# Products with values one slot later, and in one tile width for both layers

## The chip, the cores and the metric

The kernel runs on one core of a Trainium2 chip. The metric is the time of one execution on the device in microseconds (us), as the median of several runs. The page and the trace come from one profiled execution.

The names of the engines: PE is TensorE (PEld its weight loads, which overlap its matmuls), DVE is VectorE, ACT is ScalarE, POOL is GpSimd, SP is SyncE, which here only issues DMAs.

## The reference

Sixteen graphs of 512 tokens with 256 features go through two attention layers with a residual each. `adj` is a 512 x 512 boolean matrix per graph.

```python
h = jnp.maximum(_layernorm(x), 0.0)
x = x + layer0(h, adj)        # 4 heads of 64; adj is what may be attended
h = jnp.maximum(_layernorm(x), 0.0)
x = x + layer1(h, adj)        # 8 heads of 32; adj is what may NOT be attended

# layer 0, per head
sim = where(adj, q @ k.T * 64**-0.5, -max)
out = softmax(sim) @ v;  return concat(out) @ Wo + bo

# layer 1, per head
m = embs @ map_w.T + map_b;  n = m_head / norm(m_head)
cos_adj = (n @ n.T) * ~sm > 0.1
p = softmax(where(sm, -1e10, q @ k.T / sqrt(32))) * keep     # q, k from m
a = cos_adj * p
out = relu((a @ sem_h) @ gcn_W.T / (a.sum(-1) + 1))          # sem_h from embs
```

## The kernel before

**Units.** Attention is cut into units: one head, one tile of 128 query rows, all 512 keys. A layer 0 unit is called X, a layer 1 unit Y. A step is a chunk (half of the features) and a query tile, 8 steps in all; in each there are two X units and four Y units. `Plan` (L115) lays them out in bodies. Body k works on layer 0 of graph k+1 and on layer 1 of graph k-1, in 8 steps of six slots, in the order Y0 Y1 X0 X1 Y2 Y3 (`PATTERN`), so 48 slots. Bodies 1 to 14 have both layers. Bodies -2, -1 and 0 at the start are shorter (`HEAD_SLOTS`), with X units or none; bodies 15 and 16 have Y units alone.

**What a unit goes through.** PE makes its scores (`scores`; L478 for X, both heads of a pair in X0's slot, L485 for Y). DVE adds the mask and takes the minimum (`mask_and_max`, L643), ACT takes the exponential and its sum (`exp`, L775). For X, DVE inverts the sum (L651) and POOL scales the row by it (L952). For Y, PE makes the cosines two slots later (`cosines`, L490) and DVE drops what lies under the threshold (`select`, L655). Five slots behind the scores, PE transposes the four 128 x 128 blocks of the unit (`turn_weights`, through the helper at L444) into one of two PSUM banks, and ACT copies them to `prob_t` (`copy_turned`, L784). A turn waits until ACT has copied the unit two before it, as there are two banks.

**Products with values.** For each step, `times_values` multiplies the turned probabilities of all six units with the values: L516 for X, whose head is 64 columns wide, and L522 for Y, with 32 columns. Both write one work bank; ACT copies it to `o_t` (L797). This task is called `pv`, and its slot is the step's last slot plus `LAG_PV`. It waits for `turn_copied` of the step's last unit, Y3.

**Fills.** Everything else that PE does is a fill, which `FILLS` (for the heads `HEAD_FILLS`) puts in a slot by hand: an entry is (task, graph ahead of the body, part, slot). `h0_turn` and `h1_turn` transpose the normalised input, `q0`, `k0`, `v0`, `q1`, `k1`, `mv` are projections (L464), `n_turn` transposes the scaled m, `out_proj` is L600, and `finish` transposes layer 1's output back. Each fill and each `pv` takes the next of two work banks (`take_work`), so it waits until the fill two before it has been emptied. ACT or DVE empties them (`empty`); for `out_proj` DVE adds into `x_kept` (L714), for `finish` it scales (L724) and adds (L727). POOL splits what ACT left in `stage` into a high and a low part (`take_parts`, L899, L901). `STEPS_AT` does the same by hand for the other work of DVE and POOL: layer norm statistics, masks, norms (POOL's power at L929).

**Order within a slot.** Every engine walks the same slots in order and does what is its own there. PE: scores, cosines of two slots ago, turn of five slots ago, fills. DVE: mask and minimum, selection or inverse of two slots ago, emptying, steps. ACT: copy of the turn of five slots ago, exponential, emptying. POOL: scaling of two slots ago, parts, steps. An engine whose next instruction waits does nothing behind it.

Of the kernel before, what the change touches and what calls it, by code (L numbers as in the profile page):

```python
# [13 lines left out]
P = 128  # L14
# [16 lines left out]
TURN_RING = 9  # L31
WORK_BANKS = 2
SCORE_BANKS = 4

LAG_COS, LAG_SELECT, LAG_TURN, LAG_PV = 2, 2, 5, 6

FILLS = (
# [5 lines left out]
)  # L44

# [12 lines left out]
)  # L59

FOLD_GCN, FOLD_GCN_B, FOLD_Q, FOLD_K, FOLD_QK_B = range(5)
# [4 lines left out]
    -1: (("v0", 0, 0, 3), ("v0", 0, 1, 4), ("fold", 0, FOLD_GCN, 6), ("fold_bias", 0, FOLD_GCN_B, 7),  # L66
         ("fold", 0, FOLD_Q, 8), ("fold", 0, FOLD_K, 9), ("h0_turn", 1, 0, 11), ("h0_turn", 1, 1, 12), ("q0", 1, 0, 14),
         ("k0", 1, 0, 15)),
    0: (("q0", 1, 1, 1), ("out_proj", 0, 0, 2), ("k0", 1, 1, 4), ("out_proj", 0, 1, 6), ("v0", 1, 0, 6), ("v0", 1, 1, 7),
        ("fold_bias", 0, FOLD_QK_B, 8), ("h1_turn", 0, 0, 10), ("h1_turn", 0, 1, 10),  # L70
# [14 lines left out]
        ("m_square", 0, 0, 12), ("m_square", 0, 1, 13), ("m_sums", 0, 0, 14), ("m_norms", 0, 0, 14), ("n_scale", 0, 0, 15),  # L85
        ("m_square", 0, 2, 14), ("m_square", 0, 3, 15), ("m_sums", 0, 1, 16), ("m_norms", 0, 1, 16), ("n_scale", 0, 1, 17),
# [126 lines left out]
def attention_layers(nc, x, adj, wq, wk, wv, wo, bo, map_w, map_rows, map_b, map_b_cols,  # L213
                     qk_b, q_w, k_w, gcn_w, gcn_b, gcn_head_w, out):
    graphs, tokens, dim = x.shape
    QT = tokens // P
    DC = dim // P
    H0, H1 = 4, 8
    D0, D1 = dim // H0, dim // H1
# [11 lines left out]
    with ctx:  # L231
        def sb(name, shape, dt=F32):
            return ctx.enter_context(nc.sbuf_tensor(name, shape, dt))
# [36 lines left out]
        v0 = sb("v0_sb", [P, QT, dim])  # L270
# [8 lines left out]
        mask0, mask1 = sb("mask0_sb", [P, QT, tokens], BF16), sb("mask1_sb", [P, QT, tokens], BF16)  # L279
        prob = sb("prob", [P, PROB_RING, tokens])  # L280
        prob_t = sb("prob_t", [P, TURN_RING, QT, P])
# [42 lines left out]
        def wait_out(eng, task, g, part):  # L324

            engine, count = plan.out[task, g, part]
            eng.wait_ge(bank_emptied[engine], count)
# [114 lines left out]
        def _(pe):  # L442
# [62 lines left out]
            def times_values(dst, k, step):  # L505

                xs = [plan.of["X", k + 1, step, j] for j in range(HC0)] if ("X", k + 1, step, 0) in plan.of else []
                ys = [plan.of["Y", k - 1, step, j] for j in range(HC1)] if ("Y", k - 1, step, 0) in plan.of else []
                pe.wait_ge(turn_copied, max(u.n for u in xs + ys) + 1)
                if step == 0 and xs:  # L510
                    wait_out(pe, "v0", k + 1, 1)
                if step == 0 and ys:
                    wait_out(pe, "mv", k - 1, QT - 1)
                for c in range(QT):
                    for u in xs:
                        last = nc.tensor.matmul(dst[D0 * u.j:D0 * u.j + D0, 0:P],  # L516
                                                v0[:, c, u.head * D0:(u.head + 1) * D0],
                                                prob_t[:, u.n % TURN_RING, c, :], start=c == 0, stop=c == QT - 1,
                                                skip_group_check=True)
                for c in range(QT):  # L520
                    for u in ys:
                        last = nc.tensor.matmul(dst[D1 * u.j:D1 * u.j + D1, P:2 * P],  # L522
                                                v1[u.graph % 2][:, c, u.head * D1:(u.head + 1) * D1],
                                                prob_t[:, u.n % TURN_RING, c, :], start=c == 0, stop=c == QT - 1,
                                                skip_group_check=True)
                return last
# [52 lines left out]
            def fill(key):  # L579
                task, g, part = key  # L580
                dst = take_work(key)
                if task == "pv":
                    last = times_values(dst, g, part)
                elif task in ("fold", "fold_bias"):
                    last = fold(dst, part)
                else:
                    await_operands(task, g, part)
# [30 lines left out]
            for k, s, a in plan.walk():  # L618
                u = plan.unit_at[a]
                if u and not (u.kind == "X" and u.j == 1):  # L620
                    scores(u)
                u = plan.lagged(a, LAG_COS)
                if u and u.kind == "Y":
                    cosines(u)
                u = plan.lagged(a, LAG_TURN)
# [377 lines left out]
```

## Time and profile before

| what | value |
| --- | --- |
| median of 3 runs | 1612.59 us (1612.59 to 1613.86) |
| profiled execution, its own time | 1612.88 us |
| its span | 1611.1 us |
| PE busy | 1500.3 us, 93% |
| ACT busy | 1142.9 us, 71% |
| DVE busy | 1093.5 us, 68% |
| POOL busy | 987.6 us, 61% |
| mean granted clock of TensorE | 0.995 of full speed |

Busy time of an engine is the sum of its rows without overlaps. In a timeline row the first number is the start in us from the span's start, the second the time from the first start to the last end of the rows merged; a matmul's row includes its way through the array, so rows in a stream overlap, and the distance between starts tells what one costs. A float32 matmul of the program leaves two records. The profiled execution's own time is 0.3 us above the median.

### The profile page before, as it was taken

The numbers are of one execution on the slowest core, as the hardware profiler recorded it, in microseconds if no ns is written. First come the engines' busy times: TensorE is split into PE (matmuls) and PEld (weight loads), VectorE is DVE, ScalarE is ACT, GpSimd is POOL, SyncE is SP. The second block draws the span as 40 slices with busy tenths as digits, with TensorE's granted clock in tenths as the row PEclk, the third lists the DMA queues.
The fourth block names the chain that finished last, engine by engine and source line by source line (L and its number), as shares of the span: only waits on it lengthen the run. The fifth ranks groups of instructions, "written<-read, shape, count | busy, mean of one in ns | idle before, by whom it ended". The sixth has DMA issues, their size and how long they took to land.

```text
span 1611.1 us, 39743 instructions
## 1 busy us (share of the span) xinstructions
PE 1500.3 (93%) x13612; PEld 1176.1 (73%) x13612; DVE 1093.5 (68%) x3423; ACT 1142.9 (71%) x2696; POOL 987.6 (61%) x1298
## 2 busy tenths in 40 slices
PE   6987999999999999999999999999999999999898
PEld 4765777777777777777777777777777777777665
DVE  5635766667676676766667676676766667676787
ACT  3544776777777777776777777777777777777687
POOL 3566674847668575674847668475674847664520
PEclk9998999999999999999999999999999999999999
DMA  4004323243212433233232212333233232212350
GB/s 131 15 14 183 109 116 105 107 145 118 107 54 106 145 119 119 79 119 105 106 145 107 118 54 106 144 119 119 77 118 104 111 145 113 112 34 114 116 221 17
DMA packets 88949, 172.99 MB, mean 107 GB/s; under 512 B 12464, under 2 KB 55984, under 8 KB 88752
## 3 DMA queue, kind: packets, MB, share of 16 engines
q1 hardware_dynamic: 88752, 170.46, 28.6%
q8 instruction: 112, 1.84, 0.5%
q14 instruction: 85, 0.70, 0.1%
HBM read 27.81 MB, written 8.39 MB: 22 GB/s over the span
## 4 chain that ended last, share of the span: by engine, by line
PE 68%; ACT 12%; POOL 9%; issue 7%; DVE 2%; DMA 0%; POOLq 0%; DVEq 0%; ACTq 0%
PE turn L444 15%; PE work L464 14%; PE score L478 9%; PE work L516 6%; PE score L490 6%; ACT prob L775 6%; PE work L522 6%; PE score L485 5%; PE work L600 4%; ACT prob_t L784 3%; POOL inv_norm L929 3%; PE work L444 3%; POOL parts L901 2%; POOL prob L952 1%; POOL parts L899 1%
## 5 line engine op out<-in xcount | busy, mean ns | idle before, releaser
L643 DVE CUSTOM_DVE_ANT_0 prob<-score,mask_sb 128x512 f32<-128x512 f32 x768 | 524.2, 685 | 386.9 <-PE score L485 295.3
L784 ACT COPY prob_t<-turn 128x512 f32<-128x512 f32 x768 | 447.1, 583 | 290.9 <-PE turn L444 288.7
L775 ACT ACTIVATE prob<-prob,row_min 128x512 f32<-128x512 f32 x768 | 559.7, 729 | 99.0 <-DVE row_min L643 96.6
L444 PE MATMUL turn<-ident,prob 128*128 128x128 f32 x3072 | 464.3, 274 | 26.6 <-POOL prob L952 18.2
L444 PEld LDWEIGHTS turn<-ident,prob 128*128 128x128 f32 x3072 | 373.4, 140 | 124.6 <-POOL prob L952 30.6
L655 DVE SCALAR_TENSOR_TENSOR prob<-score,prob 128x512 f32<-128x512 f32 x512 | 349.9, 686 | 5.3 <-PE score L490 3.0
L952 POOL TENSOR_SCALAR prob<-prob,sum 128x512 f32<-128x512 f32 x256 | 176.7, 692 | 101.3 <-DVE sum L651 92.9
L485 PE MATMUL score<-stacks 128*128 128x512 f32 x512 | 237.6, 464 | 1.1 <-DVE row_min L643 1.0
L490 PE MATMUL score<-stacks 128*128 128x512 f32 x512 | 220.1, 435 | 0.5
L516 PE MATMUL work<-prob_t,v_sb 128*64 128x128 f32 x2048 | 140.9, 279 | 47.9 <-ACT prob_t L784 28.2
L516 PEld LDWEIGHTS work<-prob_t,v_sb 128*64 128x64 f32 x2048 | 112.0, 137 | 77.0 <-ACT stage L816 33.4
L478 PE MATMUL score<-k_parts,q_parts 64*128 64x512 f32 x1024 | 153.3, 418 | 0.7 <-DVE k_parts L710 0.7
L775 ACT ACTIVATION_READ_ACCUMULATOR prob<-prob,row_min 128x1 f32 x768 | 149.3, 194 | 0.0
L522 PE MATMUL work<-prob_t,tok_v 128*32 128x128 f32 x4096 | 138.4, 276 | 1.0 <-ACT prob_t L784 0.8
L490 PEld LDWEIGHTS score<-stacks 128*128 128x128 f32 x512 | 96.4, 189 | 48.4 <-issue 40.7
L522 PEld LDWEIGHTS work<-prob_t,tok_v 128*32 128x32 f32 x4096 | 104.2, 109 | 23.4 <-issue 23.1
L478 PEld LDWEIGHTS score<-k_parts,q_parts 64*128 64x128 f32 x1024 | 87.2, 185 | 46.4 <-issue 34.8
L485 PEld LDWEIGHTS score<-stacks 128*128 128x128 f32 x512 | 96.5, 189 | 29.4 <-issue 22.4
L852 POOL TENSOR_SCALAR minus_mean<-mean_var 128x2 f32<-128x2 f32 x64 | 12.2, 190 | 164.6 <-DVE mean_var L673 164.5
L464 PE MATMUL work<-h_high,q_w 128*128 128x512 f32 x256 | 97.8, 423 | 5.0 <-DVE h_low L707 4.3
L464 PE MATMUL work<-h_high,k_w 128*128 128x512 f32 x256 | 96.2, 416 | 0.1
L929 POOL TENSOR_TENSOR inv_norm<-norm,minus_half 128x16 f32<-128x16 f32 x32 | 93.7, 2928 | 2.7
(107 smaller groups left out, 2211.7 us busy)
## 6 DMA issues: line engine op xcount, KB each, us to landing
stacks<-parts SPq DMA_DIRECT2D x384, 256.0 KB, 2.5
stacks<-parts SPq DMA_DIRECT2D x256, 128.0 KB, 2.2
tok<-x_dram SPq DMA_DIRECT2D x16, 512.0 KB, 3.9
adj_raw<-adj_dram SPq DMA_DIRECT2D x32, 256.0 KB, 4.6
x_kept<-x_dram SPq DMA_DIRECT2D x16, 512.0 KB, 4.2
out_dram<-x_kept SPq DMA_DIRECT2D x16, 512.0 KB, 2.9
tok_v<-wq_dram SPq DMA_DIRECT2D x1, 256.0 KB, 4.6
tok_v<-wk_dram SPq DMA_DIRECT2D x1, 256.0 KB, 4.8
```

Of the source, the lines that this page charges most:

```text
L444: return nc.tensor.transpose(dst, src, ident[:, :])
L464: made = nc.tensor.matmul(dst, stat[a], mov[b], start=first and n == 0, stop=last and n == 2)
L478: made = nc.tensor.matmul(dst[:, :], q0_parts[rows, u.chunk, a, q], k0_parts[rows, u.chunk, b, :], start=n == 0, stop=n == 3)
L485: nc.tensor.matmul(banks[0][:, :], stacks[:, u.chunk, u.j, STACK_Q, q], stacks[:, u.chunk, u.j, STACK_K, :], start=True, stop=True).then_i ...
L490: nc.tensor.matmul(dst[:, :], stacks[:, u.chunk, u.j, STACK_NS, u.tile * P:(u.tile + 1) * P], stacks[:, u.chunk, u.j, STACK_NM, :], start= ...
L516: last = nc.tensor.matmul(dst[D0 * u.j:D0 * u.j + D0, 0:P], v0[:, c, u.head * D0:(u.head + 1) * D0], prob_t[:, u.n % TURN_RING, c, :], sta ...
L522: last = nc.tensor.matmul(dst[D1 * u.j:D1 * u.j + D1, P:2 * P], v1[u.graph % 2][:, c, u.head * D1:(u.head + 1) * D1], prob_t[:, u.n % TURN ...
L643: nc.vector.tensor_tensor_reduce(out=prob[:, r, :], in0=score_bank[plan.score_ring[u.n] % SCORE_BANKS][:, :], in1=(mask0, mask1)[layer][:, ...
L655: nc.vector.scalar_tensor_tensor(out=prob[:, r, :], in0=score_bank[plan.cos_ring[u.nth] % SCORE_BANKS][:, :], scalar=COS_MIN, in1=prob[:, ...
L775: nc.scalar.activation(prob[:, r, :], prob[:, r, :], ACT.Exp, bias=row_min[:, r:r + 1], scale=-1.0, accum_out=total).then_inc(exped, 1)
L784: nc.scalar.copy(prob_t[:, u.n % TURN_RING].rearrange("p c q -> p (c q)"), turn_bank[u.n % 2][:, :]).then_inc(turn_copied, 1)
L952: nc.gpsimd.tensor_scalar(prob[:, r, :], prob[:, r, :], sum0[:, col:col + 1], 1.0, ALU.mult, ALU.mult).then_inc(normed, 1)
```

## The change

`LAG_PV` is 7 and not 6, so each `pv` stands one slot later: in slots 0, 6, ..., 42 of a body (step s of body k in slot 6s + 12) and no more in 5, 11, ..., 47. In `FILLS`, `v0` part 0 moves from slot 5 to 6, `k1` part 0 from 24 to 23 and part 1 from 30 to 29, `finish` of the body before from 31 to 32, `out_proj` part 0 from 43 to 44; layer 1's statistics and normalisation move from 44 to 45. Body 0's tables move in like manner. In `times_values`, an X head's 64 columns are made as two products of 32 columns.

```diff
-LAG_COS, LAG_SELECT, LAG_TURN, LAG_PV = 2, 2, 5, 6
+LAG_COS, LAG_SELECT, LAG_TURN, LAG_PV = 2, 2, 5, 7
 FILLS = (
-    ("k0", 1, 1, 1), ("v0", 1, 0, 5), ("out_proj", 0, 1, 7), ("v0", 1, 1, 8), ("finish", -2, 1, 9),
+    ("k0", 1, 1, 1), ("v0", 1, 0, 6), ("out_proj", 0, 1, 7), ("v0", 1, 1, 8), ("finish", -2, 1, 9),
...
-    ("q1", 0, 0, 21), ("k1", 0, 0, 24), ("n_turn", 0, 0, 26), ("q1", 0, 1, 27), ("k1", 0, 1, 30), ("finish", -1, 0, 31),
+    ("q1", 0, 0, 21), ("k1", 0, 0, 23), ("n_turn", 0, 0, 26), ("q1", 0, 1, 27), ("k1", 0, 1, 29), ("finish", -1, 0, 32),
...
-    ("out_proj", 1, 0, 43), ("q0", 2, 1, 46),
+    ("out_proj", 1, 0, 44), ("q0", 2, 1, 46),
...
-    ("ln1_stats", 1, 0, 44), ("ln1_apply", 1, 0, 44),
+    ("ln1_stats", 1, 0, 45), ("ln1_apply", 1, 0, 45),
...
                 for c in range(QT):
                     for u in xs:
-                        last = nc.tensor.matmul(dst[D0 * u.j:D0 * u.j + D0, 0:P],
-                                                v0[:, c, u.head * D0:(u.head + 1) * D0],
-                                                prob_t[:, u.n % TURN_RING, c, :], start=c == 0, stop=c == QT - 1,
-                                                skip_group_check=True)
+
+                        for i in range(0, D0, D1):
+                            last = nc.tensor.matmul(dst[D0 * u.j + i:D0 * u.j + i + D1, 0:P],
+                                                    v0[:, c, u.head * D0 + i:u.head * D0 + i + D1],
+                                                    prob_t[:, u.n % TURN_RING, c, :], start=c == 0, stop=c == QT - 1,
+                                                    skip_group_check=True)
```

First place: PE in slots 11 and 12 of a body, from the score of slot 11 on (`tok_v` is the source of `h1_turn`). Before:

```order
L485 MATMUL score<-stacks 128x512
L444 MATMUL turn<-ident,prob 128x128 x4
L444 MATMUL work<-ident,tok_v 128x128 x4
L516 MATMUL work<-prob_t,v_sb 64x128 x8
L522 MATMUL work<-prob_t,tok_v 32x128 x16
L485 MATMUL score<-stacks 128x512
L490 MATMUL score<-stacks 128x512
L444 MATMUL turn<-ident,prob 128x128 x4
```

Now:

```order
L485 MATMUL score<-stacks 128x512
L444 MATMUL turn<-ident,prob 128x128 x4
L444 MATMUL work<-ident,tok_v 128x128 x4
L485 MATMUL score<-stacks 128x512
L490 MATMUL score<-stacks 128x512
L444 MATMUL turn<-ident,prob 128x128 x4
L518 MATMUL work<-prob_t,v_sb 32x128 x16
L524 MATMUL work<-prob_t,tok_v 32x128 x16
```

The score, the cosine and the turn of slot 12 stand ahead of the products, and layer 0's products are 16 and not 8.

Second place: DVE in slots 31 to 33 (`work<-work,factor` and what follows is the emptying of `finish`). Before, from slot 31's selection:

```order
L655 SCALAR_TENSOR_TENSOR prob,picked<-score,prob 128x512
L724 TENSOR_TENSOR work<-work,factor 128x512
L727 SCALAR_TENSOR_TENSOR x_kept<-work,x_kept 128x4x128
L643 ISA prob,row_min<-score,mask_sb 128x512
L643 ISA row_min 128x1
L655 SCALAR_TENSOR_TENSOR prob,picked<-score,prob 128x512
L643 ISA prob,row_min<-score,mask_sb 128x512
```

Now:

```order
L657 SCALAR_TENSOR_TENSOR prob,picked<-score,prob 128x512
L645 ISA prob,row_min<-score,mask_sb 128x512
L645 ISA row_min 128x1
L657 SCALAR_TENSOR_TENSOR prob,picked<-score,prob 128x512
L726 TENSOR_TENSOR work<-work,factor 128x512
L729 SCALAR_TENSOR_TENSOR x_kept<-work,x_kept 128x4x128
L645 ISA prob,row_min<-score,mask_sb 128x512
```

The emptying of `finish` stands between the masks of X0 and X1, where it stood ahead of both.

Third place: PE in slots 43 and 44, from the turn of X0 on. Before:

```order
L444 MATMUL turn<-ident,prob 128x128 x4
L600 MATMUL work<-wo_sb,o_t 128x256 x4
L478 MATMUL score<-k_parts,q_parts 128x512 x8
L490 MATMUL score<-stacks 128x512
L444 MATMUL turn<-ident,prob 128x128 x4
```

Now:

```order
L444 MATMUL turn<-ident,prob 128x128 x4
L478 MATMUL score<-k_parts,q_parts 128x512 x8
L490 MATMUL score<-stacks 128x512
L444 MATMUL turn<-ident,prob 128x128 x4
L602 MATMUL work<-wo_sb,o_t 128x256 x4
```

`out_proj` stands behind the turn of X1, where it stood ahead of X's scores.

## Rows read from the trace of the kernel before

**Rows 1.** The page's section 1: busy us, share of the span, instructions.

```profile
PE 1500.3 (93%) x13612; PEld 1176.1 (73%) x13612; DVE 1093.5 (68%) x3423; ACT 1142.9 (71%) x2696; POOL 987.6 (61%) x1298
```

**Rows 2.** Stretch table, one body: length, busy us of PE, PEld, DVE, ACT, POOL, clock, DMA.

```profile
643.00:739.70 96.70, 92.33 (x850) 72.80 (x850) 66.58 (x211) 71.52 (x169) 63.74 (x84) 1.00 0.30 110
```

**Rows 3.** Waits in one body (643.9 to 740.6): us in total, times, longest.

```profile
PE work L516 <- ACT prob_t L784: 2.0, 4, 0.7
...
PEld work L522 <- issue: 1.4, 8, 0.2
...
PE work L516 <- ACT stage L816: 1.2, 1, 1.2
...
PE turn L444 <- POOL prob L952: 0.8, 2, 0.6
```

**Rows 4.** Timeline of PE, the products of slot 41: start, us, instruction.

```profile
702.02 1.09 PE L516 MATMUL work<-prob_t,v_sb 128*64 128x128 f32 x16
703.05 1.08 PE L522 MATMUL work<-prob_t,tok_v 128*32 128x128 f32 x32
704.06 0.50 PE L485 MATMUL score<-stacks 128*128 128x512 f32 x1
```

**Rows 5.** Timeline, slots 11 to 14.

```profile
642.95 1.09 PE L516 MATMUL work<-prob_t,v_sb 128*64 128x128 f32 x16 [1.23 <-ACT stage L816]
...
645.91 0.48 PE L485 MATMUL score<-stacks 128*128 128x512 f32 x1
...
646.26 1.29 POOL L901 TENSOR_TENSOR h_low<-stage,h_high 128x512 fp32r<-128x512 f32 x1
...
648.80 0.71 PE L464 MATMUL work<-mv_w,h_high 128*128 128x512 f32 x2
```

**Rows 6.** Timeline, slots 5 to 7.

```profile
723.71 0.58 ACT L784 COPY prob_t<-turn 128x512 f32<-128x512 f32 x1
...
724.43 1.09 PE L516 MATMUL work<-prob_t,v_sb 128*64 128x128 f32 x16 [0.56 <-ACT prob_t L784]
...
729.37 0.60 PE L444 MATMUL turn<-ident,prob 128*128 128x128 f32 x4
```

**Rows 7.** Timeline, slots 21 to 25.

```profile
668.25 2.93 POOL L929 TENSOR_TENSOR inv_norm<-norm,minus_half 128x16 f32<-128x16 f32 x1
...
672.03 0.66 PE L444 MATMUL turn<-ident,prob 128*128 128x128 f32 x4 [0.58 <-POOL prob L952]
```

**Rows 8.** Timeline, slots 29 to 37.

```profile
684.99 0.69 POOL L952 TENSOR_SCALAR prob<-prob,sum 128x512 f32<-128x512 f32 x1
...
685.71 0.69 DVE L727 SCALAR_TENSOR_TENSOR x_kept<-work,x_kept 128x512 f32<-128x512 f32 x1
...
686.23 0.60 PE L444 MATMUL turn<-ident,prob 128*128 128x128 f32 x4
...
689.24 0.59 ACT L816 ACTIVATE stage<-work 128x512 f32<-128x512 f32 x1
...
693.18 1.29 POOL L901 TENSOR_TENSOR h_low<-stage,h_high 128x512 fp32r<-128x512 f32 x1
...
694.61 0.47 PE L464 MATMUL work<-h_high,q_w 128*128 128x512 f32 x1
```

**Rows 9.** The page's section 5: groups, busy us, mean ns, idle before.

```profile
L643 DVE CUSTOM_DVE_ANT_0 prob<-score,mask_sb 128x512 f32<-128x512 f32 x768 | 524.2, 685 | 386.9 <-PE score L485 295.3
...
L775 ACT ACTIVATE prob<-prob,row_min 128x512 f32<-128x512 f32 x768 | 559.7, 729 | 99.0 <-DVE row_min L643 96.6
```

**Rows 10.** Timeline, slots 43 to 1 of the next body.

```profile
705.92 0.66 PE L444 MATMUL turn<-ident,prob 128*128 128x128 f32 x4 [0.22 <-POOL prob L952]
...
706.41 1.89 PE L600 MATMUL work<-wo_sb,o_t 128*128 128x256 f32 x8
...
707.76 0.70 POOL L952 TENSOR_SCALAR prob<-prob,sum 128x512 f32<-128x512 f32 x1
...
710.07 0.48 PE L490 MATMUL score<-stacks 128*128 128x512 f32 x1
...
717.30 0.60 PE L444 MATMUL turn<-ident,prob 128*128 128x128 f32 x4
```

More of the change, by code:

```diff
@@ L68 @@
          ("k0", 1, 0, 15)),
-    0: (("q0", 1, 1, 1), ("out_proj", 0, 0, 2), ("k0", 1, 1, 4), ("out_proj", 0, 1, 6), ("v0", 1, 0, 6), ("v0", 1, 1, 7),
-        ("fold_bias", 0, FOLD_QK_B, 8), ("h1_turn", 0, 0, 10), ("h1_turn", 0, 1, 10),
+    0: (("q0", 1, 1, 1), ("out_proj", 0, 0, 3), ("k0", 1, 1, 4), ("v0", 1, 0, 6), ("out_proj", 0, 1, 7), ("v0", 1, 1, 7),
+        ("fold_bias", 0, FOLD_QK_B, 8), ("h1_turn", 0, 0, 10), ("h1_turn", 0, 1, 11),
         ("mv", 0, 0, 12), ("mv", 0, 1, 13), ("mv", 0, 2, 14), ("mv", 0, 3, 15), ("q1", 0, 0, 16), ("k1", 0, 0, 18),
```

4 rows, old and new, of the table HEAD_STEPS are left out of this document.

## Prediction

> **What bounds the kernel.** I began with the page's busy shares: TensorE (PE) is busy 93% of the span, no other engine over 71% [rows 1]. So PE sets the time, and the question is what PE waits for. The stretches table comes next: a full body (48 slots, one graph further in each layer) lasts 96.70 us, of which PE is busy 92.33 [rows 2]; five such bodies lay within 0.1 us of each other, so one body read closely stands for all 14 that have both layers. The list of waits in one body names PE's gaps: 2.0 us in four waits of the layer 0 products (L516) for ACT's copy into `prob_t`, 1.2 us in one wait for ACT's `stage` copy, 0.8 us in two waits of a turn for POOL, and 1.4 us in eight gaps ahead of L522's weight loads that no semaphore explains [rows 3]. All that the change addresses is therefore some 3.2 + 1.4 us per body, or 65 us in 14. The reader is to see in the rest that most of it can't be had, because another engine's chain is close behind.
>
> **The tile change.** One step of products takes 702.02 to 704.06: 16 records at 64 columns in 1.03 us, then 32 at 32 columns in 1.01 [rows 4]. Twice the records at half the width take the same time, so the 16 that become 32 should cost no more: 25 ns a record. What disappears is the gap between the two kinds. 1.01 us includes one such gap (to the 128-column matmul behind it); without it 32 records would take about 0.81 to 0.85, and the pair 1.84 instead of 2.04. I take 0.2 us per step; the ends are 0 (the gap is not from the width) and 0.2, as eight gaps make 1.4 to 1.6 us per body [rows 3]. The 16 steps of layer 0 alone and the 16 of layer 1 alone have no such pair and gain nothing. 
>
> **The extra slot.** The products of a step now stand behind the next slot's score, cosine and turn (0.92 us of PE work: in [rows 5] it is 645.91 less 642.95 + 2.04), so ACT has that much longer. But that turn, of the second Y head, waits for the same copy: a turn needs the copy of the unit two before it, which is the one that the products needed. So a wait of the products is not removed; it moves ahead by score and cosine (about half of the 0.92) and only its rest is left. I go through the body at each of its eight products, and compare the time at which PE reaches the next fixed point. A chain that starts on PE before the products and comes back to PE behind them takes away what it can't spare.
>
> Step 7 of the body before (slot 5, now 6). Waits 0.56 us; the copy starts at 723.71 and ends at 724.29 [rows 6]. The turn waits 0.3 us for it, and the products start 0.5 us later, at 724.9. From their start to the turn of X0 it was 4.94 us [rows 6]; now it is 0.2 less for the gap and 0.9 less for what already stands ahead of them, so that turn comes at 728.7 instead of 729.37. Gain 0.6.
>
> Step 0 (slot 11, now 12). Waits 1.23 us for the `stage` copy of h1_turn, since it takes that bank. The products still start at 642.95, but score, cosine and turn already stand before them, so the next step's score comes at 642.95 + 1.84 = 644.8 instead of 645.91: gain 1.1 [rows 5]. What could be late next is POOL's `h_low`, which ends at 647.55 and which `mv` at 648.80 needs: it can spare 1.25, so it just holds.
>
> Step 1 (slot 17, now 18): no wait; gain 0.2. Step 6 (slot 47, now 0): the same 0.2, counted below.
>
> Step 2 (slot 23, now 24). Waits 0.31. Behind it, the turn of X0 at 672.03 waits for POOL, which runs a power of 2.93 us from 668.25 and then scales X0 [rows 7]. That chain starts at the fill `q1` of slot 21, ahead of the products, and nothing in it moves. Whatever PE gains between is handed back there: gain 0. `k1` moving from slot 24 to 23 changes neither that nor POOL's order.
>
> Steps 3 and 4 (slots 29 and 35, now 30 and 36). They wait 0.36 and 0.75 (with the 0.56 and the 0.31 they are the four waits of [rows 3]), and with two gaps 1.5 us are at stake. But POOL is busy without a gap from slot 26 on until 685.68, where it finishes scaling X1 [rows 8]. The turn of X1 stood at 686.23; PE will be there about 1 us sooner (0.56 of gains, and `finish` no longer ahead of it), and waits till 685.74. Then comes `finish`, now behind that turn. On DVE its two operations of 0.69 us (L724, L727) come between the masks of X0 and X1 instead of ahead of both, and wait for PE's four transposes. Counted from the turn of X1: transposes end at 1.04, the two operations at 2.45, the mask of X1 (0.69) at 3.1 and its exp (0.73) at 3.9 [rows 9]; ACT's `stage` copy of h0_turn started 3.01 after the turn [rows 8], and will start 0.9 later. From it POOL makes `h_high` and `h_low` twice, ends at 694.47, and `q0` starts at 694.61, 8.38 after the turn [rows 8]. New: 685.74 + 8.38 + 0.9 = 695.0. So both steps' gains are gone and 0.4 us is lost.
>
> Steps 5 and 6 (slots 41 and 47). There is no wait to remove. The turn of X0 at 705.92 waits for POOL, as before. `out_proj` (L600, some 1.8 us of issue) stood between it and the next turn, and covered POOL's scaling of X1, which ends at 708.46 [rows 10]. Now the turn of X1 comes first and waits for that, then `out_proj` runs: 708.52 + 0.45 + 1.8 = 710.8, against 710.07 for the same cosine [rows 10]. That is 0.7 lost; step 6's 0.2 comes back before the turn of X0 at 717.30 [rows 10], leaving 0.5. DVE's `x_kept` addition, the layer norm statistics and POOL's normalising shift by as much as 2.5 us; by my count POOL's scaling of X0 then ends 0.2 us before its turn needs it.
>
> **The sum.** 0.6 + 1.1 + 0.2 + 0 - 0.4 - 0.5 = 1.0 us per body, 14 us in 14 bodies. The two bodies at either end have one layer each and are taken as unchanged. The profiled execution took 1612.88 us (its span 1611.1), 0.3 over the median of 1612.59. So 1598.9 for such an execution and 1598.5 for the median.
>
> **The rivals.**
> A, the waits simply go: no chain of POOL's holds PE. For it speaks that only 0.8 us of turns waiting for POOL are listed; against it, that two of those chains are already at zero slack and a third has 0.55. The five waits give 3.2 less the rests (0.3, 0.3 and 0.5), and eight gaps 1.6: 3.7 per body, 52 in all, 1561.
> B, the tile change does not do what it says: the gap stays, because it is not between two widths, or because the added loads use it up. Four places of the sum lose 0.2 each: 0.2 per body, 3 us, 1610. Against it, the list has that gap eight times in a body, once for each pair [rows 3].
> C, slower: `finish` and `out_proj`, now behind the turn of X1, cost their full length. Place: DVE's queue at slots 32 and 44, where the mask of X1 stands behind them. Price: 1.38 (two operations) and 1.8 (L600) instead of 0.9 lost, against 1.9 gained: 1.3 per body, +18, 1631. It decides from the point where the two losses together exceed 1.9 us per body, as they would if nothing behind them had slack.
> D, slower: 64 loads and matmuls in a row can't hold 25 ns each. If the added pairs cost what the 64-wide ones do, 1.03/16 = 64 ns, each of 128 steps takes 1.0 us more, less the gains: about +115. It decides at 14 us over 2048 added pairs, 7 ns each. This is also the place of the rule quoted above. Against it: 32 in a row hold the pace.
>
> **Chances.** Forecast 0.60, A 0.12, B 0.10, C 0.13, D 0.05. The forecast alone spans 1586 to 1609 (each term off by 0.2 to 0.5 us per body). To hold 8 in 10, the range reaches to 1570, a part of A, and to 1614, taking in B and C's milder half; what is left out is A's and C's ends and D. A measurement of this kernel can tell 0.2%, 3.2 us, from no change. Faster: the forecast, A and half of B, 0.77. Same: half of B and C's half near zero, 0.11. Slower: the rest of C, and D, 0.12.
>
> **What would show it.** A body of 95.7 us. The products of a step in about 1.84 us, with no gap between layer 0's and layer 1's. PE's waits for `prob_t` at the products gone, in their place some 0.3 us at the turn ahead of them in slots 6 and 36. A wait of 0.5 at the products of slot 12. POOL named more often: the turn of X0 in slot 25 about 1.0 us, the turns of X1 in slots 32 and 44 about 0.5, and `q0` of slot 37 over 1 us for `h_low`. I would be wrong if the waits for POOL stayed at 0.8 us per body, if `q0` did not wait, or if a step of products took 2 us.

## The result, and the profile after

| kernel | median | its runs | ratio to before |
| --- | --- | --- | --- |
| before | 1612.59 us | 1612.13 to 1613.86 | 1 |
| changed | 1598.61 us | 1595.37 to 1601.49 | 0.9911 (0.9899 to 0.9923) |

The change makes the kernel 14.0 us, 0.9%, faster; the forecast was 1598.5. The interval of the ratio leaves out 1, so the gain is clear of the noise. The profiled execution took 1601.45 us (its span 1599.7), 11.4 less than that of before. The engines' totals, from the page's section 1 of the changed kernel:

```profile
PE 1495.7 (94%) x15660; PEld 1179.7 (74%) x15660; DVE 1094.4 (68%) x3423; ACT 1135.4 (71%) x2696; POOL 991.6 (62%) x1298
```

PE has 2048 more records and is busy 4.6 us less than in [rows 1]: the added records cost it nothing. One body of the changed kernel in the stretch table (columns as in [rows 2]):

```profile
639.80:735.70 95.90, 91.76 (x979) 72.92 (x979) 66.63 (x212) 70.98 (x169) 64.03 (x84) 1.00 0.30 111
```

It lasts 95.89 us by the starts of its first products, against 96.71 before (each the difference of like rows one body apart; [rows 2] is rounded to its window). That is 0.82 less, and 11.5 in 14 bodies, which is all that the two profiled executions differ by. Waits in that body (635 to 731; us in total, times, longest):

```profile
PEld turn L444 <- POOL prob L954: 3.8, 4, 1.6
...
PE turn L444 <- POOL prob L954: 2.3, 4, 1.1
...
PEld work L518 <- issue: 1.0, 6, 0.2
...
PE turn L444 <- ACT prob_t L786: 0.8, 2, 0.5
...
PE work L464 <- POOL h_low L903: 0.6, 1, 0.6
...
PE work L518 <- ACT stage L818: 0.3, 1, 0.3
```

Beside [rows 3] this is the whole story in small. The 2.0 us in which products waited for `prob_t` are gone. Turns now wait 0.8 for it; 0.3 of that, at slot 5, stood there before too, so 0.5 of the 2.0 stands at a turn, the one of slot 36. The wait for `stage` went from 1.2 to 0.3, and the eight gaps ahead of L522's loads have no row any more. But turns that wait for POOL went from 0.8 us to 2.3, and `q0` waits for `h_low`, which it did not do before. In the chain of waits of the whole run, POOL's share rose from 9% to 22% and PE's fell from 68% to 57%; this is the page's section 4, first of the kernel before, then of the changed one:

```profile
PE 68%; ACT 12%; POOL 9%; issue 7%; DVE 2%; DMA 0%; POOLq 0%; DVEq 0%; ACTq 0%
...
PE 57%; POOL 22%; ACT 10%; issue 8%; DVE 2%; DMA 0%; POOLq 0%; DVEq 0%; ACTq 0%
```

The body's places, in the timeline of the changed kernel (slots 12 to 14, then 24 and 25):

```profile
639.78 1.08 PE L518 MATMUL work<-prob_t,v_sb 128*32 128x128 f32 x32 [0.34 <-ACT stage L818]
...
641.67 0.50 PE L485 MATMUL score<-stacks 128*128 128x512 f32 x1
...
644.58 0.71 PE L464 MATMUL work<-mv_w,h_high 128*128 128x512 f32 x2
...
663.97 1.08 PE L518 MATMUL work<-prob_t,v_sb 128*32 128x128 f32 x32
664.87 1.06 PE L524 MATMUL work<-prob_t,tok_v 128*32 128x128 f32 x32
665.85 0.50 PE L485 MATMUL score<-stacks 128*128 128x512 f32 x1
...
667.73 0.66 PE L444 MATMUL turn<-ident,prob 128*128 128x128 f32 x4 [1.14 <-POOL prob L954]
```

A step of products takes 665.85 less 663.97, 1.88 us, where [rows 4] has 2.04. The first 32 records take 0.90 (28 ns each), the second 0.98 with the way to a 128-column matmul. The last row is the one that swallows gains: its wait for POOL was 0.58 in [rows 7].

Slots 32 to 37 of the same kernel, where `finish` now follows the turn of X1:

```profile
681.46 0.66 PE L444 MATMUL turn<-ident,prob 128*128 128x128 f32 x4 [0.41 <-POOL prob L954]
...
682.59 0.70 DVE L726 TENSOR_TENSOR work<-work,factor 128x512 f32<-128x512 f32 x1 [0.62 <-PE work L444]
...
683.32 0.69 DVE L729 SCALAR_TENSOR_TENSOR x_kept<-work,x_kept 128x512 f32<-128x512 f32 x1
...
683.93 0.68 DVE L645 CUSTOM_DVE_ANT_0 prob<-score,mask_sb 128x512 f32<-128x512 f32 x1
...
685.38 0.58 ACT L818 ACTIVATE stage<-work 128x512 f32<-128x512 f32 x1
...
686.58 0.63 PE L444 MATMUL turn<-ident,prob 128*128 128x128 f32 x4 [0.49 <-ACT prob_t L786]
...
690.74 0.48 PE L464 MATMUL work<-h_high,q_w 128*128 128x512 f32 x1 [0.56 <-POOL h_low L903]
```

From the turn to `q0` it is now 9.28 us and was 8.38 [rows 8]; the `stage` copy starts 3.92 after the turn and started 3.01 after it. And slots 43 to 1 of the next body:

```profile
702.06 0.65 PE L444 MATMUL turn<-ident,prob 128*128 128x128 f32 x4 [0.40 <-POOL prob L954]
...
704.68 0.65 PE L444 MATMUL turn<-ident,prob 128*128 128x128 f32 x4 [0.40 <-POOL prob L954]
705.17 1.89 PE L602 MATMUL work<-wo_sb,o_t 128*128 128x256 f32 x8
706.72 0.59 PE L490 MATMUL score<-stacks 128*128 128x512 f32 x1
...
713.76 0.60 PE L444 MATMUL turn<-ident,prob 128*128 128x128 f32 x4
```

`out_proj` stands behind the second turn and covers nothing of POOL's scaling. It takes 1.55 us there (705.17 to 706.72), where in slot 43 it took 1.82 up to X's scores (706.41 to 708.23 before). The cosine of slot 45 comes 4.66 us after the turn of X0; in [rows 10] it was 4.15.

Put side by side, by fixed points of the body (the wait named is the one that now ends last there):

| stretch | before | after | gain | forecast |
| --- | --- | --- | --- | --- |
| X0 slot 1 to X0 slot 7 | 12.07 | 11.59 | 0.48 | 0.6 |
| X0 slot 7 to score slot 13 (ACT `stage`, 0.34) | 13.24 | 12.20 | 1.04 | 1.1 |
| to `q1`, slot 21 | 17.19 | 17.09 | 0.10 | 0.2 |
| to X0 slot 25 (POOL, 1.14) | 8.93 | 8.97 | -0.04 | 0 |
| to X1 slot 32 (POOL, 0.41) | 14.20 | 13.73 | 0.47 | 0.49 |
| to `q0`, slot 37 (`h_low`, 0.56) | 8.38 | 9.28 | -0.90 | -0.9 |
| to X0 slot 43 (POOL, 0.40) | 11.31 | 11.32 | -0.01 | 0 |
| to cosine slot 45 (POOL, 0.40) | 4.15 | 4.66 | -0.51 | -0.7 |
| to X0 slot 1 | 7.23 | 7.04 | 0.19 | 0.2 |
| body | 96.71 | 95.89 | 0.82 | 1.0 |

### The profile page after: what moved, and what is told of

It reads as the page before. It is cut to its first block, busy times and chain, and to the rows that moved or that the text cites. A ratio compares the mean times of both kernels' runs of the same rounds, so it can differ in the third digit from the quotient of the medians.

```text
span 1599.7 us, 43839 instructions
## 1 busy us (share of the span) xinstructions
PE 1495.7 (94%) x15660; PEld 1179.7 (74%) x15660; DVE 1094.4 (68%) x3423; ACT 1135.4 (71%) x2696; POOL 991.6 (62%) x1298
## 4 chain that ended last, share of the span: by engine, by line
PE 57%; POOL 22%; ACT 10%; issue 8%; DVE 2%; DMA 0%; POOLq 0%; DVEq 0%; ACTq 0%
PE work L464 14%; PE turn L444 13%; PE score L478 7%; ACT prob L777 5%; PE score L490 5%; PE work L518 4%; PE score L485 4%; POOL parts L903 4%; POOL prob L954 4%; PE work L602 4%; PE work L524 4%; POOL inv_norm L931 3%; PE work L444 3%; POOL parts L901 2%; POOL h_low L903 2%
## 5 line engine op out<-in xcount | busy, mean ns | idle before, releaser
L518 PE MATMUL work<-prob_t,v_sb 128*32 128x128 f32 x4096 | 139.3, 277 | 4.4 <-ACT stage L818 4.4
L518 PEld LDWEIGHTS work<-prob_t,v_sb 128*32 128x32 f32 x4096 | 104.6, 110 | 28.5 <-issue 18.6
L524 PEld LDWEIGHTS work<-prob_t,tok_v 128*32 128x32 f32 x4096 | 113.2, 110 | 3.5 <-issue 3.5
L931 POOL TENSOR_TENSOR inv_norm<-norm,minus_half 128x16 f32<-128x16 f32 x32 | 93.8, 2930 | 2.7
```

The costliest lines, as they stand in the source:

```text
L518: last = nc.tensor.matmul(dst[D0 * u.j + i:D0 * u.j + i + D1, 0:P], v0[:, c, u.head * D0 + i:u.head * D0 + i + D1], prob_t[:, u.n % TURN_R ...
```

## The experiments

All were timed in five rounds against the kernel before, whose median was 1612.46 to 1613.46 in these calls. "Body" is the distance of the products' first row in two successive bodies of the profile. Edits are against the changed kernel unless something else is said.

**e0: the changed kernel again.** How firm is the number, and where do its runs differ?

> The changed kernel once more. Its four runs fell at 1595.4, 1595.8, 1601.5 and 1601.5 us, and the profiled one was 1601.45, 11.4 under the profiled one of before, which is what 14 bodies of 95.89 instead of 96.71 us give. If the 6 us between the two groups lie in the start or the end of the program, its bodies stay at 95.9 us in every run; if they come from the bodies, a profile of a short run shows bodies of 95.5 us.

Measured: 1597.67 us (1596.66 to 1598.76), ratio 0.9899 (0.9884 to 0.9914); body 95.88. The profiled execution took 1598.68 us, 2.8 less than the first one of this same kernel, with bodies that agree to 0.01 us. So the difference between these two lies outside the 14 bodies, and the last section shows where.

**e1: the slots alone.** Layer 0's products go back to 64 columns:

```diff
-                        for i in range(0, D0, D1):
-                            last = nc.tensor.matmul(dst[D0 * u.j + i:D0 * u.j + i + D1, 0:P],
-                                                    v0[:, c, u.head * D0 + i:u.head * D0 + i + D1],
...
+                        last = nc.tensor.matmul(dst[D0 * u.j:D0 * u.j + D0, 0:P],
+                                                v0[:, c, u.head * D0:(u.head + 1) * D0],
...
```

> The changed kernel with layer 0's products in tiles of 64 columns again: the slots alone. My theory: the gap between the widths is back (0.15 us a step), but only four of the eight steps of a body pass it on, since POOL holds the other four. Body 0.5 to 0.6 us longer than the changed kernel's 95.89, so 96.4 to 96.5, and 7 to 8 us slower than it: the slots alone are worth 3 to 4 us of the 14. Rival: the gain came from the extra slot, and the body stays within 0.1 us of 95.9.

Measured: 1609.02 us (1608.27 to 1609.96), ratio 0.9971 (0.9960 to 0.9983), body 96.46, as two rows of its timeline show:

```profile
642.13 1.09 PE L516 MATMUL work<-prob_t,v_sb 128*64 128x128 f32 x16 [0.34 <-ACT stage L816]
...
738.59 1.09 PE L516 MATMUL work<-prob_t,v_sb 128*64 128x128 f32 x16 [0.34 <-ACT stage L816]
```

The extra slot with its moved fills is worth 0.25 us a body, and the tiles on top of it 0.57. The bodies came as expected; by the medians the run is 11.4 us slower than e0 and not 7 to 8, so some 3 us of that lie outside the bodies; in which place stays open.

**e2: the tiles alone.** The kernel before with layer 0's products in 32 columns (the change's hunk in `times_values` and nothing of its tables):

```diff
-                        last = nc.tensor.matmul(dst[D0 * u.j:D0 * u.j + D0, 0:P],
-                                                v0[:, c, u.head * D0:(u.head + 1) * D0],
...
+                        for i in range(0, D0, D1):
+                            last = nc.tensor.matmul(dst[D0 * u.j + i:D0 * u.j + i + D1, 0:P],
+                                                    v0[:, c, u.head * D0 + i:u.head * D0 + i + D1],
...
```

> The kernel before with layer 0's products in tiles of 32 columns, no slot moved. My theory: the pair of products takes 1.89 us instead of 2.04 in each step; the steps of slots 23, 35 and 41 hand it back at POOL, five pass it on, body 96.0 to 96.1 us instead of 96.71, 9 to 10 us faster than before. Rival (a step of products costs the same or more, the gap is not of the width): no faster than before.

Measured: 1601.87 us (1601.63 to 1602.84), ratio 0.9928 (0.9916 to 0.9940); body 96.0, so 0.7 a body. The wait for `stage` is back at 1.23, and one pair of products lasts 1.88:

```profile
638.37 1.08 PE L518 MATMUL work<-prob_t,v_sb 128*32 128x128 f32 x32 [1.23 <-ACT stage L818]
...
697.00 1.08 PE L518 MATMUL work<-prob_t,v_sb 128*32 128x128 f32 x32
697.89 1.06 PE L524 MATMUL work<-prob_t,tok_v 128*32 128x128 f32 x32
698.88 0.50 PE L485 MATMUL score<-stacks 128*128 128x512 f32 x1
```

This decides against rival B, and shows that the smaller-looking part of the change brings most of it: alone, the parts are worth 0.25 and 0.7 us a body, together 0.82.

**e3: `finish` back in slot 31.** The term of -0.9 says that `finish` behind the turn of X1 delays DVE's mask of X1. Ahead of it, as before, it should not.

```diff
-    ("q1", 0, 1, 27), ("k1", 0, 1, 29), ("finish", -1, 0, 32),
+    ("q1", 0, 1, 27), ("k1", 0, 1, 29), ("finish", -1, 0, 31),
```

> The changed kernel with finish of part 0 back in slot 31. My theory: DVE's two operations stand ahead of both masks again, and from the turn of X1 in slot 32 to q0 in slot 37 it is 8.4 us again and not 9.3. The turn itself is set by POOL and stays. Body 0.9 us shorter, 95.0, about 12 us faster than the changed kernel. Rival: q0's wait comes from POOL's own load (it has h_high and h_low to make twice), and moving finish changes neither q0's wait of 0.56 us nor the time.

Measured: 1594.26 us (1593.28 to 1595.28), ratio 0.9880 (0.9866 to 0.9893), body 95.44: half of what I expected. Its timeline:

```profile
676.01 0.63 PE L444 MATMUL work<-ident,o_t 128*128 128x128 f32 x4 [0.37 <-ACT o_t L799]
...
678.03 0.60 PE L444 MATMUL turn<-ident,prob 128*128 128x128 f32 x4
...
686.43 0.47 PE L464 MATMUL work<-h_high,q_w 128*128 128x512 f32 x1 [0.56 <-POOL h_low L903]
```

The mechanism holds: turn of X1 to `q0` takes 8.40, as before the change. What I had left out is a cost of the old slot: with the products a slot later, `o_t` is copied a slot later, and `finish` in slot 31 waits 0.37 for it. With its transposes ahead of the turn again, X1 comes 0.41 later in the body (678.03 less 635.94 is 42.09, 681.46 less 639.78 is 41.68).

**e7: `finish` in slot 36.** There it stands far behind X1's mask and has `o_t` long since.

```diff
-    ("q1", 0, 1, 27), ("k1", 0, 1, 29), ("finish", -1, 0, 32),
+    ("q1", 0, 1, 27), ("k1", 0, 1, 29), ("finish", -1, 0, 36),
```

> The changed kernel with finish of part 0 in slot 36, ahead of the products. In slot 31 it gave 0.44 us per body and not 0.9: from the turn of X1 to q0 it was 8.40 us as expected, but the turn itself came 0.44 later, since finish stood ahead of it again and waited 0.37 for ACT's copy of the products. In slot 36 it stands ahead of neither the turn of slot 32 nor the mask of X1. My theory: both gains, turn of X1 13.7 us after the turn of X0 in slot 25, q0 8.4 behind it; body 95.0, 12 us faster than the changed kernel. Rival: DVE's 1.4 us then delay masks elsewhere or the bank of h0_turn is late, and q0 comes no sooner than with finish in slot 31 (body 95.45).

Measured: 1586.45 us (1586.01 to 1587.17), ratio 0.9840 (0.9825 to 0.9855), body 94.95, 0.94 less than the changed kernel's.

```profile
675.09 0.66 PE L444 MATMUL turn<-ident,prob 128*128 128x128 f32 x4 [0.39 <-POOL prob L954]
...
679.84 0.60 PE L444 MATMUL work<-ident,o_t 128*128 128x128 f32 x4
...
683.53 0.47 PE L464 MATMUL work<-h_high,q_w 128*128 128x512 f32 x1
```

The turn of X1 stands where it did in the body (41.61 us from its start, against 41.68), `q0` follows 8.44 behind it, and its wait for `h_low` is gone. The 0.9 that the sum took off for `finish` is thus shown by taking it away.

**e4: `out_proj` back in slot 43,** and with it layer 1's statistics and normalisation in 44.

```diff
-    ("out_proj", 1, 0, 44), ("q0", 2, 1, 46),
+    ("out_proj", 1, 0, 43), ("q0", 2, 1, 46),
...
-    ("ln1_stats", 1, 0, 45), ("ln1_apply", 1, 0, 45),
+    ("ln1_stats", 1, 0, 44), ("ln1_apply", 1, 0, 44),
```

> The changed kernel with out_proj of part 0 back in slot 43 and the statistics behind it in 44. My theory: out_proj again covers POOL's scaling of X1, the wait of 0.4 us at the turn of slot 44 goes, and from the turn of X0 in slot 43 to the cosine of slot 45 it is 4.15 us again and not 4.66. Body 0.5 us shorter than 95.89, 7 us in all. Rival, after finish in slot 31 gave half of what I expected because it then waited for ACT's copy of the products: out_proj in slot 43 meets the same wait, and the body stays at 95.9.

Measured: 1590.58 us (1588.71 to 1590.82), ratio 0.9861 (0.9845 to 0.9878), body 95.24, 0.65 less, where I expected 0.5. Its timeline:

```profile
697.89 0.66 PE L444 MATMUL turn<-ident,prob 128*128 128x128 f32 x4 [0.38 <-POOL prob L954]
...
702.03 0.48 PE L490 MATMUL score<-stacks 128*128 128x512 f32 x1
```

From the turn of X0 to the cosine it is 4.14 us, as before the change, and the turn of X1 between them no longer waits. So a cost at this place is confirmed, and its cause: `out_proj` in slot 43 covers POOL's scaling of X1, in slot 44 it doesn't. Its `o_t` is there in slot 43 even with the products a slot later. The gain here is 0.52; the rest of the 0.65 is spread over other places.

**e5: the norms a slot earlier.** In the changed kernel the turn of slot 25 waits 1.14 us for POOL, which has a power of 2.93 us in its queue [rows 7]. The steps that lead to it move up by one slot:

```diff
-    ("m_sums", 0, 1, 21), ("m_norms", 0, 1, 21), ("n_scale", 0, 1, 22),
+    ("m_sums", 0, 1, 20), ("m_norms", 0, 1, 20), ("n_scale", 0, 1, 21),
```

> The changed kernel with the sums and norms of m's second half in slot 20 and its scaling in 21, one slot earlier. POOL is idle there, waiting 3.8 us for q1's stage copy, so the power of 2.93 us fits before q1's parts. My theory (this power holds the turn of X0 in slot 25): its wait of 1.14 us goes, body 1.1 us shorter, 94.8, about 15 us faster than the changed kernel, and the body's other waits keep their lengths. Rival (POOL's total load there counts, not where the power stands): the next turn that waits for POOL, slot 32's, takes up most of it, body 95.5 or more.

Measured: 1587.06 us (1584.23 to 1590.83), ratio 0.9845 (0.9827 to 0.9862), body 95.06, 0.83 less. That turn waits 0.39 now and no longer 1.14, which is 0.75 of the 0.83 (of the 1.1 expected):

```profile
659.96 0.66 PE L444 MATMUL turn<-ident,prob 128*128 128x128 f32 x4 [0.39 <-POOL prob L954]
```

The forecast had this gain as 0 because it put all of it down to that chain; the run bears this out. The 0.3 that didn't come stand in the same row: the wait was to go, and 0.39 of it is left. In e5 POOL starts the power at 653.24 and then runs `q1`'s parts, the scaling of m and that of X0 (659.21) behind it without a gap, so the chain starts sooner but still ends last.

**e10, e11: the change on a base with POOL's chain loosened.** Norms in slot 20 as in e5, and layer 0's second statistics a slot later; e10 is the kernel before with both, e11 the changed kernel with both.

```diff
-    ("m_sums", 0, 1, 21), ("m_norms", 0, 1, 21), ("n_scale", 0, 1, 22),
-    ("ln0_stats", 2, 1, 28), ("ln0_apply", 2, 1, 28),
+    ("m_sums", 0, 1, 20), ("m_norms", 0, 1, 20), ("n_scale", 0, 1, 21),
+    ("ln0_stats", 2, 1, 29), ("ln0_apply", 2, 1, 29),
```

> The kernel before with the two POOL moves alone: m's second half of norms in slot 20 and its scaling in 21, layer 0's second half of the layer norm in slot 29. My theory (POOL's chains take back what the change gives in slots 24 to 36): in the kernel before they held only the turn of slot 25, by 0.6 us, so they are worth 0.6 to 0.7 us per body here, body 96.05, 9 us faster than before, against about 1.2 on the changed kernel. Rival (the moves are good in themselves, whatever PE's pace): the same 1.2 us per body in both, body 95.5.

> The changed kernel with the same two moves. The norms alone gave 0.84 us per body; the layer norm's should add 0.4, the wait at the turn of slot 32. Body 94.65, 17 us faster than the changed kernel. The change itself is then worth 1.4 us per body instead of 0.82, some 20 us instead of 11.5. Rival: POOL's wait at slot 32 was not from the layer norm, body 95.0.

Measured: e10 1608.43 us (1607.91 to 1609.18), ratio 0.9973 (0.9962 to 0.9983), body 96.44; e11 1578.78 us (1577.93 to 1582.99), ratio 0.9795 (0.9781 to 0.9808), body 94.57. The second came as expected, the first missed by 0.4 a body. DVE's and PE's rows of e10 show it, with the row of the kernel before for the same products at the end:

```profile
660.54 0.69 DVE L643 CUSTOM_DVE_ANT_0 prob<-score,mask_sb 128x512 f32<-128x512 f32 x1 [0.43 <-PE score L478]
...
661.77 1.08 DVE L739 TENSOR_REDUCE norm<-tok 128x16 f32<-128x512 f32 x1
...
665.50 1.09 PE L516 MATMUL work<-prob_t,v_sb 128*64 128x128 f32 x16 [0.71 <-ACT prob_t L784]
...
666.39 1.09 PE L516 MATMUL work<-prob_t,v_sb 128*64 128x128 f32 x16 [0.31 <-ACT prob_t L784]
```

The reduction of 1.08 us, now a slot earlier, stands ahead of a mask in DVE's queue. ACT's exponential waits 0.30 for that mask, the copy into `prob_t` stands behind it in ACT's queue, and the products of slot 23 wait 0.71 for it, where they waited 0.31: the 0.4 that is missing. In e11 the products stand one slot later and have no such wait. So the change's worth depends on the base: 0.82 a body as it was made, 1.87 (96.44 less 94.57; 29.7 us by the medians) on this one, where the turn of slot 25 waits 0.38 for POOL and no longer 1.14 and the turn of slot 32 has no wait. Part of the 1.87 is the 0.4 that the earlier reduction costs the kernel before.

**e9: all four placements together,** that is e11 and, on top of it:

```diff
-    ... ("finish", -1, 0, 32),
+    ... ("finish", -1, 0, 36),
...
-    ("out_proj", 1, 0, 44), ("q0", 2, 1, 46),
+    ("out_proj", 1, 0, 43), ("q0", 2, 1, 46),
...
-    ("ln1_stats", 1, 0, 45), ("ln1_apply", 1, 0, 45),
+    ("ln1_stats", 1, 0, 44), ("ln1_apply", 1, 0, 44),
```

> All of these at once on the changed kernel: finish in slot 36, out_proj in 43, norms in 20, and layer 0's second half of the layer norm in slot 29 instead of 28, so that POOL scales X1 ahead of it. If the waits are separate (my theory), the gains add: 0.9 + 0.5 + 1.1 + 0.4 = 2.9 us per body, 93.0, 40 us faster than the changed kernel, some 1558. Rival: one engine's load is behind several of the waits, and less than half of that is left, body 94.5 or more.

Measured: 1560.52 us (1558.78 to 1563.16), ratio 0.9680 (0.9666 to 0.9695): 2.3% less than the changed kernel by the two ratios (0.9680 / 0.9911). Body 93.24, 2.65 less than the changed kernel's, where the sum of the separate gains had been expected to give 2.9:

```profile
622.87 1.08 PE L518 MATMUL work<-prob_t,v_sb 128*32 128x128 f32 x32 [0.33 <-ACT stage L818]
...
716.11 1.08 PE L518 MATMUL work<-prob_t,v_sb 128*32 128x128 f32 x32 [0.33 <-ACT stage L818]
```

The waits in that body (620 to 713.2) that are left on PE:

```profile
PE turn L444 <- POOL prob L954: 0.8, 2, 0.4
...
PE turn L444 <- ACT prob_t L786: 0.6, 2, 0.3
...
PE work L518 <- ACT stage L818: 0.3, 1, 0.3
```

POOL is back at 0.8 us, the waits for `prob_t` at the products haven't returned. Most of the separate gains add up, so no load of one engine stands behind them all.

**e12: e9 with layer 0's products in 64 columns,** e1's edit on e9:

```diff
-                        for i in range(0, D0, D1):
...
+                        last = nc.tensor.matmul(dst[D0 * u.j:D0 * u.j + D0, 0:P],
...
```

> The fastest version so far (finish 36, out_proj 43, norms 20, layer norm 29), with layer 0's products in tiles of 64 columns again. With the chains of POOL loosened, seven of eight steps should feel the gap of 0.14 to 0.15 us: body 94.2 instead of 93.20, 14 us slower than with 32 columns, where in the changed kernel it was 0.58 us per body. Rival (the gap is worth four steps whatever else waits): body 93.8.

Measured: 1571.37 us (1569.85 to 1572.74), ratio 0.9743 (0.9730 to 0.9757), body 93.93. 0.7 us a body, 10.9 in all, is what the tiles are worth even where POOL gives way. I expected 94.2, with seven of eight steps passing the gap on; it is nearer to the rival's 93.8. By the starts of the products in both traces five steps pass on 0.13 to 0.16 each. Three hand it back: those of slots 24 and 42 at the turn of X0 behind them, whose wait for POOL is 0.39 in e9 and 0.24 and 0.23 here, and that of slot 36 ahead of `q0`, which starts 0.71 behind the turn before it in e9 and 0.56 here.

## Why the prediction held, and where it didn't

**The sum.** The forecast was 1.0 us a body; it is 0.82. That the median meets 1598.5 to 0.1 is luck: 14 times 0.82 is 11.5, and the 14.0 between the medians has some 2.5 in it that, as far as the profiled executions show, lie outside the bodies and that no step of mine foresaw. By its own working, for one execution against another, the forecast was 14 and the profile gives 11.4.

**The tile term was too large.** "I take 0.2 us per step": it measured 0.14 to 0.16 (2.03 or 2.04 to 1.88 or 1.89). I had guessed that 32 records without the gap take 0.81 to 0.85 us from 25 ns a record; they take 0.90. [rows 3] gives 1.4 us for eight gaps, 0.175 each and not 0.2. Four places count this term, so it is 0.2 too large in the sum. By the table they fell short by 0.12, 0.06, 0.10 and 0.01, and the rest by 0.07; 0.19 came back at `out_proj`, so two errors of opposite sign leave the missing 0.2. The mechanism is as forecast: doubling the records at half the width costs nothing, and the pair has no gap of its own (e2, e12).

**The waits of the products moved as said.** At slot 12, 1.04 came of 1.1, with a rest of 0.34 (I wrote 0.5). At slot 6, 0.48 of 0.6. The 0.3 that I put at the turn ahead of it has no row of its own: that turn comes 0.26 later than its place in the stream (720.90 against 720.64), and the listed 0.32 is the turn of slot 5, which waited 0.31 before. `mv` starts 2.91 behind the score of slot 13 and did so 2.89 before, so "it just holds" was right.

**What POOL takes back.** All of slot 24's gain went into the turn of slot 25, whose wait grew from 0.58 to 1.14 (said: 1.0). X1's turns wait 0.41 in slot 32 and 0.40 in slot 44 (said: 0.5 each). X0's in slot 43 went from 0.22 to 0.40, which I hadn't listed. e5 shows the first by removing it.

**The moved fills.** `finish` costs 0.90 (said: 0.9), shown by e7. `out_proj` costs 0.51 by the table, 0.52 at this place in e4 (said: 0.7). I had taken its length as 1.8 from slot 43, where X's scores follow it, whose rows have 64*128; ahead of a cosine, with 128*128, it takes 1.55. In slot 7 of the changed kernel, ahead of X's scores, it takes 1.83 (629.90 to 631.73); that the neighbour's tile makes the difference is not tested. Rival C, that they cost their full 1.38 and 1.8, is wrong in size. In place it is right at slot 32; at slot 44 what costs is POOL's scaling that nothing covers, and not DVE's queue.

**A step that missed.** "`q0` of slot 37 over 1 us for `h_low`": it waits 0.56. The time at which `q0` starts was right (9.28 behind the turn, as the sum had it); but part of the wait stands earlier, 0.49 us in slot 36, where the turn waits for `prob_t` (I had said 0.3). I had listed each wait by itself and not taken the first off the second.

**The other rivals.** A (52 us) would need every step to keep its gain; e9 comes to 52 us, but only with four other placements. D, records that can't hold 25 ns in a row: they hold 28, and twice 32 in a row take 1.88 us where 64 ns each would be over 4. The Trainium skill, "TensorE: Matmul & The Clock Gate", section "Wait — 56ns, not 53.3ns?", has about 62 ns per MATMUL with hardware decode off; at 28 ns a record that doesn't bind here either.

**To carry over.** A wait that ends on another engine's copy is worth only the slack of whatever chain ends next: go through the body by fixed points on PE and give back each gain at the first turn that POOL already holds. When a stage moves by a slot, the fills that move with it are changes of their own, and together they can cost more than half of what the stage gains: here two of them took 1.4 us of the 2.3 us a body that the rest brought, and moving them elsewhere gave it back (e7, e4). Look for neighbours in different tile widths before looking for fewer instructions.

## What the runs showed of the hardware

**A change of tile width has a price.** Going from 64-column products to 32-column ones costs PE about 0.15 us, visible before as "issue" ahead of the weight loads [rows 3] and as 2.04 against 1.88 us for a pair. The Trainium skill, "TensorEngine Tiling (Array Packing)", section "Key Properties", says that changing the tiling mode, not just the tile, drains the array. By that rule a step has one drain fewer after the change. The trace agrees as far as one gap of 0.15 us a step is gone; that the gap is a drain no row shows. The width as such costs nothing: at 128 moving columns, 16 records at 64 columns take 1.03 us with the gap, and 32 at 32 take 0.90.

**The clock differs in the tail from run to run.** Both profiled executions of the changed kernel have the same bodies and differ by 2.8 us. Ahead of the first body the first execution is already 0.6 us behind e0. The next 0.4 are lost at a place in the tail where PE waits 2.5 us for POOL in both, and in the kernel before as well. First the changed kernel, then the kernel before:

```profile
1489.10 1.09 PE L444 MATMUL work<-ident,tok_v 128*128 128x128 f32 x4 [2.50 <-POOL tok_v L863]
...
1502.01 0.63 PE L444 MATMUL work<-ident,tok_v 128*128 128x128 f32 x4 [2.50 <-POOL tok_v L861]
```

The wait is as long; the four transposes take 1.09 us in the one and 0.63 in the other. The granted clock of the changed kernel is 0.50 from 1489 to 1492, the lower of the two levels (1.2 GHz); in e0 it falls to 0.50 too, but later, and in the kernel before it stays at 1.00. From the turn ahead of the wait to the first `mv` fill it is 9.47 us in the changed kernel (1486.00 to 1495.47), 9.06 in e0 and 8.97 before. The orders differ, and the `mv` fill waits for POOL in two of the three, so these differences are not the clock's alone.

The largest part lies behind that fill: from it to the end the first execution takes 104.2 us, e0 102.5, so 1.7 of the 2.8. The stretch table, first the changed kernel, then e0 from the same fill on (columns as in [rows 2]):

```profile
1495.50:1520.00 24.50, 22.59 (x164) 18.14 (x165) 18.07 (x48) 13.90 (x33) 16.48 (x16) 0.93 0.00 1
...
1494.40:1518.90 24.50, 22.60 (x177) 18.30 (x177) 19.16 (x54) 15.68 (x35) 16.53 (x16) 1.00 0.00 1
```

PE is busy as long in both and gets 164 records done in the one, 177 in the other. The timeline shows where the clock fell, in the same order:

```profile
1515.65 0.87 PE L444 MATMUL work<-ident,tok_v 128*128 128x128 f32 x4 [1.91 <-POOL tok_v L939]
...
1514.51 0.63 PE L444 MATMUL work<-ident,tok_v 128*128 128x128 f32 x4 [1.90 <-POOL tok_v L939]
```

Both wait 1.9 us for POOL. Behind it the first has a granted clock of 0.51 from 1515.8 to 1519.3, e0 has 1.00, and the way from this row to the next `k1` fill takes 5.39 us (to 1521.04) against 3.80 (to 1518.31). So the same wait is followed by the lower clock in one execution of a kernel and not in another; what decides between them these traces don't show.

The two executions without a trace at either end of the changed kernel's runs fit this: 1595.37 us at a mean granted clock of 0.998, 1601.49 at 0.990. The kernel before lies within 2 us. That its waits would all fall alike is argued only.
